# Squares for the head norms as products on GpSimd, ahead of the preceding step's power, in place of ScalarE's squares

### What is the reference?

```python
def _head_rmsnorm(x, gamma):
    norm = jnp.linalg.norm(x, axis=-1, keepdims=True)
    normed = x / jnp.maximum(norm, 1e-12)
    scale = (gamma + 1.0) * DIM_HEAD ** 0.5
    return normed * scale[None, :, None, :]
...
q = x @ Wq                      # 128 -> 16 heads of 64
kv = x @ Wkv
k, v = jnp.split(kv, 2, axis=-1)
...
q = _head_rmsnorm(q, q_gamma)
k = _head_rmsnorm(k, k_gamma)
sim = jnp.einsum('bhid,bhjd->bhij', q, k)
sim = jnp.tanh(sim / SOFTCLAMP) * SOFTCLAMP
...
x = x + _L0_attn_ref(...)       # then _L0_ffn_ref, _L1_attn_ref, _L1_ffn_ref
```

### What was edited?

ScalarE's a_qk keeps the two copies and loses the square. GpSimd's step for a_qk waits for both copies and, from the third step of a sequence on, for the reduction two steps back that frees the sq buffer; it then multiplies raw by itself into sq. After the product it makes the power of the preceding step; the last step of a sequence makes its own power too. VectorE's code and ORDER are the same.

```diff
+            def head_power(i, q):
+
+                heads = slice(q % 4 // 2 * H, q % 4 // 2 * H + H)
+                pool.wait_ge(ss_ready.sem, ss_ready.at(i, q + 1))
+                pool.tensor_tensor(rn[:, q % 2, heads], ss[:, q % 2, heads], half_neg[:, 0:H], ALU.pow).then_inc(rn_ready.sem, 1)
+
             def head_norms(i, b, part, t):
 
-                pool.wait_ge(ss_ready.sem, ss_ready.at(i, 4 * b + 2 * part + t + 1))
-                heads = slice(part * H, part * H + H)
-                pool.tensor_tensor(rn[:, t, heads], ss[:, t, heads], half_neg[:, 0:H], ALU.pow).then_inc(rn_ready.sem, 1)
+                q = 4 * b + 2 * part + t
+                features = raw[:, t, part * INNER:part * INNER + INNER]
+                pool.wait_ge(raw_copied.sem, raw_copied.at(i, 2 * q + 2))
+                if q % 4 >= 2:
+                    pool.wait_ge(ss_ready.sem, ss_ready.at(i, q - 1))
+                pool.tensor_tensor(sq[:, t, :], features, features, ALU.mult).then_inc(squared.sem, 1)
+                if q % 4:
+                    head_power(i, q - 1)
+                if q % 4 == 3:
+                    head_power(i, q)
...
-                act.wait_ge(raw_copied.sem, raw_copied.at(i, 2 * q + 2))
-                if q % 4 >= 2:
-                    act.wait_ge(ss_ready.sem, ss_ready.at(i, q - 1))
-                act.activation(sq[:, t, :], features, ACT.Square).then_inc(squared.sem, 1)
```

### What does the profiler show before the change?

The page is one execution under the profiler, slowest core; times in us unless marked ns, Lnnn a source line. Parts: engine busy times, 40 slices in busy tenths (PEclk is TensorE's granted clock), DMA queues, the critical chain, the costliest instruction groups (busy, mean ns, idle before and its releaser), DMA issues.

```text
span 3325.5 us, 53937 instructions
## 1 busy us (share of the span) xinstructions
PE 2986.1 (90%) x19680; PEld 2530.7 (76%) x19680; DVE 2172.2 (65%) x5623; ACT 1457.4 (44%) x2305; POOL 490.2 (15%) x246
## 2 busy tenths in 40 slices
PE   6899899998999999899998999999899998999877
PEld 4687777877777777777877777877777877787765
DVE  5357676665767667666676766666676665767655
ACT  3444454444535345443444434344454444435321
POOL 1201111101111011111101111011111011111000
PEclk8889999999999999999999989999999999999967
DMA  2000000000000000000000000000000000000000
GB/s 96 4 1 3 6 3 6 2 1 6 3 6 3 6 1 3 6 3 6 2 1 6 3 6 2 3 4 3 6 3 6 2 1 6 3 6 1 4 1 4
DMA packets 19448, 19.84 MB, mean 6 GB/s; under 512 B 1120, under 2 KB 17888, under 8 KB 19040
## 3 DMA queue, kind: packets, MB, share of 16 engines
q1 hardware_dynamic: 19168, 16.03, 1.5%
HBM read 11.84 MB, written 4.19 MB: 5 GB/s over the span
## 4 chain that ended last, share of the span: by engine, by line
issue 76%; POOL 10%; PE 10%; DVE 2%; ACT 1%; POOLq 0%; DMA 0%; SPq 0%; DVEq 0%; ACTq 0%
POOL rn L452 8%; PE PS L480 3%; POOL prs L457 2%; PE PS L560 2%; PE PS L738 1%; PE PS L546 1%; POOL prs_a L446 1%; PE PS L532 1%; PE PS L645 1%; POOL xl L465 0%; PE PS L580 0%; PE PS L631 0%; PE PS L622 0%; DVE ss L944 0%; DVE arena L1159 0%
## 5 line engine op out<-in xcount | busy, mean ns | idle before, releaser
L891 ACT ACTIVATE arena<-PS 128x512 f32<-128x512 f32 x400 | 238.5, 596 | 673.9 <-PE PS L480 673.9
L560 PEld LDWEIGHTS PS<-vx,pT 128*128 128x128 f32 x4096 | 494.6, 194 | 40.0 <-issue 20.2
L560 PE MATMUL PS<-vx,pT 128*128 128x65 f32 x4096 | 499.4, 276 | 5.3 <-DVE arena L966 3.3
L452 POOL TENSOR_TENSOR rn<-ss,half_neg 128x16 f32<-128x16 f32 x128 | 376.3, 2958 | 303.9 <-DVE ss L945 303.9
L480 PE MATMUL PS<-xTh,WH 128*128 128x512 f32 x864 | 387.2, 448 | 35.5 <-DVE xTh L990 29.8
L738 PE MATMUL PS<-WF,arena 128*128 128x128 f32 x3200 | 414.3, 279 | 3.2 <-DVE arena L1165 1.4
L738 PEld LDWEIGHTS PS<-WF,arena 128*128 128x128 f32 x3200 | 384.0, 192 | 41.1 <-issue 24.8
L1159 DVE SCALAR_TENSOR_TENSOR arena<-arena,PS 128x512 f32<-128x512 f32 x400 | 274.9, 687 | 200.8 <-ACT arena L891 196.1
L798 ACT ACTIVATE pT<-PS 128x1024 f32<-128x1024 f32 x256 | 258.4, 1021 | 278.5 <-PE PS L546 276.9
L457 POOL TENSOR_TENSOR prs<-parg,half_neg 128x8 f32<-128x8 f32 (+1 forms) x64 | 74.5, 1165 | 2074.6 <-DVE parg L1047 962.8
L1180 DVE SCALAR_TENSOR_TENSOR xr<-PS,comb,xr 128x128 f32<-128x128 f32 x1024 | 287.6, 343 | 109.7 <-PE PS L738 109.2
(11 more groups left out here) (150 smaller groups left out, 4634.1 us busy)
## 6 DMA issues: line engine op xcount, KB each, us to landing
xin<-in_x SPq DMA_DIRECT2D x32, 128.0 KB, 2.2
out_x<-xr SPq DMA_DIRECT2D x16, 256.0 KB, 2.4
arena<-in_wr SPq DMA_DIRECT2D x7, 512.0 KB, 5.9
WF<-in_wf SPq DMA_DIRECT2D x1, 2240.0 KB, 14.4
arena<-in_wr SPq DMA_DIRECT2D x2, 578.0 KB, 7.1
arena<-in_wr SPq DMA_DIRECT2D x1, 196.0 KB, 7.4
arena<-in_wr SPq DMA_DIRECT2D x1, 144.0 KB, 5.8
VEC<-in_vec SPq DMA_DIRECT2D x1, 128.0 KB, 2.7
```

The costliest lines, as they stand in the source:

```text
L452: pool.tensor_tensor(rn[:, t, heads], ss[:, t, heads], half_neg[:, 0:H], ALU.pow).then_inc(rn_ready.sem, 1)
L560: last = pe.matmul(bank(A_OUT)[:, c0:c0 + DH + 1], pT[:, g % 3, e, kc, qc * P:qc * P + P], vx[:, kc, 2 * j + e, :], start=(kc == 0), stop= ...
L891: act.activation(th[:, s % 2, :], bank(B_TWO), ACT.Tanh, scale=0.5).then_inc(m.th_ready.sem, 1)
```

### How long did it take before?

| What | Value |
|---|---|
| Time, median of 3 runs | 3321.05 us (3318.45 to 3333.64) |
| Time of the profiled execution | 3327.32 us |
| Span of the profiled execution | 3325.5 us |
| TensorE matmul busy | 2986.1 us (90%) |
| TensorE weight load busy (overlaps) | 2530.7 us (76%) |
| VectorE busy | 2172.2 us (65%) |
| ScalarE busy | 1457.4 us (44%) |
| GpSimd busy | 490.2 us (15%) |
| ScalarE squares (L772) | 128, median 1.061 us |
| VectorE sums of squares (L944) | 128, median 1.219 us |
| VectorE idle until a square (L772) was ready | 109.4 us, 82 times |

### Faster or slower?

Slower: a run takes 5.7% more time than it did.

The kernel after the change took 3518.19 us (median of 4 runs, 3510.39 to 3520.43), against 3322.23 us before on the same chip: a ratio of 1.0566, 95% interval 1.0526 to 1.0606 (the two medians alone divide to 1.0590). The profiled execution took 3510.39 us, with a span of 3508.6 us, 183 us more than the span before.

A forecast was written before the change was run, and what follows sets the result against it. No engine's total was taken as the bound; what counts is when VectorE gets each block of squares. Delays of 10.2 us a unit, times 16, made 163 us, giving 3484 us; predicted 3480 us, range 3400 to 3555.

The forecast's parts named there:

- VectorE gets its squares late: Where queries and keys are made, VectorE's reductions wait for GpSimd's products; together 10.2 us a unit.
- third and fourth sums of the second half: VectorE's last two reductions there, begun at 1456.72 and 1460.94 before, would begin 5 to 6 us later.
- the size of the product: GpSimd's product of 1,024 columns was estimated at 2.2 us, from its own 512-column sum of 1.09 us.
- fk: First half: the copy of fk, behind product 2, is put off by 3.7 us, and the scores with it.
- the fourth sum 4.7: First half: the fourth reduction comes about 4.7 us later, as its product adds 1.1 us more.
- 10.2 us a unit: Delays of both halves together, times 16: 163 us more for the kernel.
- TensorE's longer idle stretches: TensorE's longer idle stretches may add some time; no size was given.
- The power in front of the product: In GpSimd's group of four steps, the third product waits for one power of 2.96 us, the fourth for two.
- The way to the other side: Products fall into GpSimd and VectorE slack, ScalarE's copies gain 1 us per half: 32 us less, 3289 us; faster: 0.05.

### Why the prediction held in direction and size, and which of its steps were off

**The main cause.** The change takes squares of 1.06 us from ScalarE and puts products of 1.92 us on GpSimd, whose powers of 2.95 us are needed in the same few microseconds. A unit makes these squares in two stretches, here called its first half (from GpSimd's power for b_norm to that for f_norm) and its second (from l_norm to l_norm2). In the second half GpSimd works 20.6 us almost without a gap at four products, a sum and four powers, and VectorE, which runs its steps in a fixed order, starts the third and fourth sums of squares 4.3 and 5.1 us later; behind them wait the scalings, the softmax and TensorE. In the first half they come 3.1 and 3.7 us later in the mean. With the order kept and the products cut to 64 columns (0.32 us) the kernel took 3335.57 us, in one run and on other data, against 3312.48 before, so the length of the products carries nearly all of the 5.7%. With the two k products of each sequence back on ScalarE the ratio was 1.0296.

**VectorE gets its squares late.** That was the prediction's mechanism, and it held. The prediction put the third and fourth sums of the second half 5 to 6 us later; they came 4.3 and 5.1 us later. The excess is the size of the product: 2.2 us was estimated from a sum of two tiles, 1.92 us was measured. The page GPSIMD Engine Reference of the Trainium skill, section 3.1, has 4497 ns for an add of 2,048 fp32 elements, by which half as many would take an estimated 2.25 us. The trace has less, and decides. In the first half the prediction put fk, VectorE's copy that the next scores need, 3.7 us later and the fourth sum 4.7. A typical pair of units shows 3.2 and 4.6 us, the mean of 15 units 3.1 and 3.7. The 4.6 is near for another reason than the one given: 0.95 us of it is score matmuls at the lower clock, and the fourth product, which the prediction had waiting for two powers, found GpSimd idle for 6.83 us and waited for its copies. So of the 10.2 us a unit that the prediction counted as late sums, 8.73 (3.68 + 5.05) were there in the mean, and that term was too large by 1.5.

**What was left out of the sum.** The prediction said that TensorE's longer idle stretches "may add some", without a figure. That is the term that was mis-sized, at nothing. From the fourth sum to the end of the half it came to 2.36 us more in the first half and 1.19 in the second, in the mean, while 1.24 us were given back behind the second half, which the prediction had not counted either: 8.73 + 2.36 + 1.19 - 1.24 = 11.04 us a unit. Matmuls ran at the lower clock for longer there: in a typical first half 8 score matmuls took 2.08 us in place of 1.13, and the 32 after them 7.04 in place of 4.82. In the first half the time of that stretch goes with its clock in each of the kernels: 26.5 us at a granted clock of 0.94 and 28.4 at 0.85 before, 31.3 at 0.78 in the change, 25.3 at 1.00 where extra matmuls filled TensorE's idle time. With that filling, 16 extra matmuls in a first half and 8 in a second, the ratio fell from 1.0566 to 1.0435; it was not tried on the kernel before, so the clock's share of the loss is not fixed by it. The time forecast was 3480 us, the time measured 3518.19. That the sum of 10.2 us a unit stands so near to 11.0 is in part luck, as a term too large and a term left out stand against each other.

**The power in front of the product.** The prediction reasoned that the third product is late because it waits for a power, the fourth because it waits for two. In the second half that describes the trace; in the first half it holds for the third product alone. As a cause it is too narrow. With every power one step further back the kernel took 3536.91 us (ratio 1.0665): in the second half the third sum came 2.3 us earlier, but a scaling then waited for its late power, and the fourth product waited for a copy that was as late as in the change. Shorter products took the loss away; the one other order that was tried did not.

**What was not foreseen: VectorE stands still while a product runs.** Its clamp of the sums, an instruction of 0.17 us, lasted up to 1.65 us, from its start until the product ended, and VectorE's busy time rose by 39.6 us in all, 26.7 of them in the clamp. In the changed kernel the clamp's part costs no time: with a clamp that is not held the ratio was 1.0614. What the other 12.9 us cost was not tried. The clamp is a second limit right behind the first: with the k squares on ScalarE as well, the same edit took the ratio from 1.0296 to 1.0190. The Trainium skill, on the page SBUF — State Buffer, section "Who interferes with whom", says that VectorE and GpSimd share a pair of SBUF ports as a lock held for a whole instruction, that a tensor_scalar in a two-port mode and an instruction with two SBUF inputs need it, and that on trn2 a tensor_reduce never does. By that rule the clamp is held as a tensor_scalar and as a tensor_tensor and free as a tensor_reduce; the runs agree, with means of 383, 381 and 186 ns.

**The way to the other side.** The prediction's rival was that the products fall into slack and ScalarE's earlier copies gain 1 us in each half. ScalarE did lose 112 us of busy time, but VectorE's idle time for squares doubled, from 109.4 to 217.5 us. Even with products of 64 columns, which take only 0.32 us, the gain did not come: the fourth sums stood 1.6 and 0.6 us earlier than before, but the halves took 48.49 and 31.57 us in the mean, against 49.20 and 31.40 before.

### What carries over to other kernels?

An engine that is 15% busy over the span can be full in the stretch that counts: add up its work between the first input and the last result needed there, and if the sum is longer than the stretch, something behind it comes late in any order of its queue. Before moving work to GpSimd beside a running VectorE, look at which VectorE instructions fall into it; a short tensor_scalar in a chain can last until the GpSimd instruction ends (here 1.65 us in place of 0.17). Price a wait that keeps TensorE idle together with the lower clock behind it, read from the matmul times of the same trace. And take the mean over all units before one unit is called typical: here the fourth sum of a first half was 4.6 us late in one pair of units and 3.7 in the mean.

### What did the runs show of the hardware that had not been expected?

- A tensor_scalar of 16 columns on VectorE lasted 0.17 us alone and 1.65 us when it began 0.28 us into a product of 1.90 us on GpSimd. A tensor_tensor with both inputs in SBUF was held alike; a tensor_reduce over 32 columns kept 0.19 us.
- The hold goes the other way too: a product that started 0.84 us after a tensor_tensor of VectorE took 2.12 us instead of 1.90, and so did the same product in each of the 15 second halves looked at.
- Twenty-four extra matmuls of 512 columns a unit, in time in which TensorE waited, made the changed kernel 1.3 points faster. But the dense block behind them, which had kept its clock at 1.00 in the change, then lost some of it (0.97, and 47.4 us became 50.1 in the mean). Why the clock falls there stays open.
